# Row maxima of two steps turned and sent as one, engine orders rewritten, the last down product in two column halves

## The chip, the cores and the metric

One core of one Trainium2 chip runs the whole program. The metric is device time in microseconds (us), the median of several executions; lower is better. The engines are TensorE (matmuls), VectorE, ScalarE, GpSimd (POOL in the profile) and SyncE (SP), which here only issues transfers.

## What is computed

A cross-attention layer and then a feed-forward layer, each on a normalized input and each with a residual, for 4 batches of 256 tokens of 256 features in float32:

```python
# xattn: 32 heads of 8 features, keys and values from a context of 256 x 128
q = (layernorm(x) @ Wq); k, v = split(ctx @ Wkv)
q, k = axial_rope(q, pos), axial_rope(k, pos)
w = softmax(q k^T / sqrt(8)); x = x + (w v) @ Wout + bout
# ffn
h = layernorm(x)
shared = square(relu(h @ up_w)) @ down_w            # 256 -> 1024 -> 256
moe = (h @ expert_weight) * sum(top2(h @ gate_w))
x = x + layernorm(shared + moe) * gamma + beta
```

## The kernel before

**Steps.** Attention is done in 32 steps M = 0 to 31. A step is one batch b = M // 8, one tile t of 128 queries and one of four head groups m; it holds 8 heads: four row strips i of 32 rows (a strip of TensorE's array each) times two halves s. For each step:

1. *Plain scores* S(M, i): matmuls with the queries on the partitions, 128 x 512 in one PSUM bank. VectorE reduces them to the negated row maximum of each head (`rd.M.i`, L769, into `mneg`).
2. *Turning the maxima.* From step 4 on (`PLAIN = 4`), GpSimd splits them into a rounded and a rest part (`mh.M`, L553 and L554, into `mnat`), TensorE transposes them (`MT.M`, L862), ScalarE copies them out of PSUM (`aMT.M`, L575, into `mT`) and SyncE sends them into free rows of `qstack` (`sM.M`, L482). Steps 0 to 3 do the same without the split.
3. *Transposed scores* ST(M, i): the same product with the keys on the partitions, in which the sent rows subtract the maximum (L902). ScalarE takes the exponential (`ex.M.i`, L649, into `probs`).
4. `PV.M`: 32 matmuls of values with probabilities (L988); VectorE turns the result back (`pT.M`, L775).

After four steps a tile of queries is whole: `do.u` divides by the sums (L782, L786: two products with both operands in SBUF) and transposes, `W.u` is the output projection, `dW.u` adds the residual, `bn2`, `rs2`, `nm2` normalize, `x2T` transposes, `E.u` is expert and gate. The feed-forward up products `up0` to `up3` run over pairs of tiles; `aup` is the relu (ScalarE), `sq` the square (L398). `dna.u` and `dnb.u` are the two halves, over the inner dimension, of the down product of tile u (L1029, 8 matmuls of 256 columns each); `dy.u` adds the expert part (L821), `bn3.u` takes mean and variance (L687, L688), `rs3.u` is the power on GpSimd (L520 adds epsilon, L521), `yg.u` and `fin.u` finish (L830, L837), `out.u` stores.

**Before the first step** come, for each batch, the transposes of context and x (`cT`, `xT`), of the sine table (`TR`), the projections `K`, `V`, `Q`, the rotary products on VectorE (`dK`, `dQ`: two products with a PSUM operand) and their sums (`pad`), the high and low parts (`hi`, `lo`), and sends that spread them by head (`sc`) into `kstack` and `qstack`.

**Order.** There is no scheduler at run time. Five strings, `PE_ORDER` to `SP_ORDER`, write out the order of every engine; each item waits on semaphores for what it needs, and all behind it in its engine's order waits too. `PE_ORDER` also gives each item its PSUM bank behind `@`, eight in all. `B.x.y` is a burst: half x of the transposed scores (half k belongs to step (k-1)//2) interleaved with half y of the plain scores. `SS.M` and `TT.M` are all the plain or all the transposed scores of one step. `id.3` is filler: three transposes of the identity whose result nobody reads. There are 29 of these (87 transposes), 17 of them before the first scores `SS.0`.

The lines the change edits most:

```python
NPROBS, NNEG = 4, 3
mneg = [sb(f"mneg{i}", [P, HG, 2]) for i in range(NNEG)]
mnat = [sb(f"mnat{i}", [P, HG, 2, 2]) for i in range(2)]
mT = [sb(f"mT{i}", [2 * HG * 2, P], f32r) for i in range(2)]
```

Of the kernel before, what the change touches and what calls it, by code (L numbers as in the profile page):

```python
# [12 lines left out]
B.11.17@4260 B.12.18@7135 PV.4@2 B.14.20@6157 MT.7@4 W.0@0 MT.8@3 B.13.19@4217 PV.5@6 B.15.21@5023 B.16.22@7416
id.3@2 MT.9@2 PV.6@5 B.17.23@0762 PV.7@4 B.18.24@3150 B.19.25@6724 MT.10@3 id.3@5 x2T.0@5 PV.8@1 B.20.26@0632
MT.11@5 E.0@7 B.21.27@6251 PV.9@0 B.22.28@4325 MT.12@6 W.1@1 B.23.29@0765 B.24.30@3241 PV.10@0 MT.13@5 B.25.31@7421
PV.11@3 B.26.32@5640 MT.14@7 V.2@1 x2T.1@3 B.28.34@5726 PV.12@4 B.27.33@1056 B.29.35@3274 MT.15@5 up1.0@1 MT.16@2
B.30.36@6457 up0.0@0 cT.3@3 B.31.37@2547 E.1@1 MT.17@6 B.32.38@0753 PV.13@6 PV.14@4 B.33.39@0513 B.34.40@7624
PV.15@1 B.35.41@0526 W.2@3 K.3@4 MT.18@0 B.36.42@2561 V.3@0 up3.0@1 MT.19@2 B.37.43@3047 up2.0@6 MT.20@5
B.38.44@2401 PV.17@3 PV.16@7 B.39.45@6504 dna.0@7 B.40.46@4523 dnb.0 MT.21@0 B.41.47@1546 PV.18@3 PV.19@0
B.42.48@2756 W.3@1 MT.22@4 B.44.50@0375 PV.20@2 B.43.49@1634 dna.1@7 MT.23@0 dnb.1 MT.24@3 B.45.51@6542 B.46.52@0137  # L20
W.4@2 x2T.2@5 B.47.53@0413 PV.21@2 B.48.54@5761 E.2@4 MT.25@0 x2T.3@2 B.49.55@3576 PV.22@2 B.50.56@1065 MT.26@3
E.3@2 x2T.4@4 B.51.57@7360 PV.23@1 PV.24@5 B.52.58@3047 B.53.59@6125 MT.27@4 up0.1@0 MT.28@3 B.54.60@7451 PV.25@6
# [6 lines left out]
bn1.0.0 bn1.0.1 ang nm1.0.0 nm1.0.1 bn1.1.0 dK.k.0 pad.k.0 dQ.q.0.0 pad.q.0.0 bn1.2.0 nm1.1.0 dQ.q.0.1 bn1.3.0
rd.0.3 rd.0.1 rd.0.2 rd.1.2 rd.0.0 rd.1.0 rd.1.3 rd.1.1 dQ.q.1.0 dK.k.1 rd.2.1 rd.2.3 rd.2.0 rd.2.2 rd.3.3 rd.3.0  # L30
rd.3.2 rd.3.1 dQ.q.2.0 dK.k.2 rd.4.3 rd.4.2 rd.4.0 rd.4.1 pT.0 rd.5.3 rd.5.2 rd.5.1 rd.5.0 rd.6.2 pad.q.2.0 pad.k.2
rd.6.0 rd.6.1 dQ.q.3.0 pT.1 rd.6.3 pT.2 rd.7.2 rd.7.3 pT.3 rd.7.0 rd.7.1 do.0 rd.8.2 rd.8.1 rd.8.3 rd.8.0 pT.4
rd.9.1 rd.9.0 dW.0 rd.9.3 rd.9.2 pT.5 rd.10.2 bn2.0 rd.10.1 rd.10.3 rd.10.0 pT.6 rd.11.2 rd.11.3 pT.7 rd.11.0
rd.11.1 rd.12.2 do.1 rd.12.1 pT.8 rd.12.3 rd.12.0 rd.13.2 rd.13.3 dE.0 pT.9 rd.13.1 rd.13.0 dW.1 rd.14.3 rd.14.0
rd.14.1 rd.14.2 bn2.1 pT.10 rd.15.3 pT.11 nm2.1 rd.15.2 rd.15.0 rd.15.1 rd.16.1 rd.16.0 pT.12 rd.16.2 rd.16.3
rd.17.3 rd.17.2 rd.17.0 rd.17.1 do.2 rd.18.3 dE.1 rd.18.2 rd.18.0 rd.18.1 pT.13 pT.14 rd.19.2 rd.19.0 rd.19.3
rd.19.1 rd.20.2 rd.20.3 pT.15 rd.20.1 dW.2 dK.k.3 rd.20.0 rd.21.2 sq0.0 bn2.2 rd.21.3 rd.21.0 lo.k.3 pT.16 rd.22.3
sq2.0 pT.17 rd.22.2 rd.21.1 do.3 rd.22.1 rd.22.0 dy.0 rd.23.3 bn3.0 rd.23.2 pT.19 pT.18 rd.23.0 dW.3 rd.23.1 rd.24.0
bn2.3 rd.24.2 rd.24.1 rd.24.3 pT.20 do.4 nm2.2 dy.1 rd.25.3 rd.25.2 rd.25.0 dW.4 rd.25.1 rd.26.2 bn2.4 pT.21 rd.26.3
rd.26.0 rd.26.1 rd.27.3 dE.2 pT.22 rd.27.2 rd.27.0 yg.0 rd.27.1 dE.3 rd.28.3 rd.28.2 pT.23 pT.24 rd.28.0 rd.28.1  # L40
rd.29.3 rd.29.2 rd.29.1 rd.29.0 pT.25 rd.30.0 rd.30.1 do.5 rd.30.3 rd.31.2 rd.30.2 rd.31.3 sq1.1 dW.5 bn2.5 fin.0
rd.31.0 rd.31.1 bn3.1 pT.27 pT.26 do.6 sq2.1 dy.2 bn3.2 pT.31 yg.1 dW.6 fin.1 pT.30 pT.28 dy.3 dE.4 pT.29 sq0.2 do.7
# [4 lines left out]
ldx.0.0 ldpos probe ldwq ldc.1 ldx.2.0 sin.0 acT.0 aTR.0 axT.0.0 sin.1 axT.0.1 stackk.0 sc.q.0.0.7 acT.1 ldexpert.0
hi.k.0 aV.0 aTR.2 hi.q.0.1 sc.q.0.1.0 sc.k.0.3 axT.1.0 aTR.1 exptab sc.q.0.1.5 sc.q.0.1.4 aMT.0 sc.k.0.5 aMT.1 aV.1
# [18 lines left out]
lo.q.0.1 nm1.2.0 pad.k.1 pad.q.1.0 nm1.3.0 lo.q.1.0 stackq.1 xb.0 lo.k.1 mh.4 stackq.3 stackq.2 mh.5 mh.6 mh.7
lo.k.2 mh.8 mh.9 lo.q.2.0 rs2.0 mh.10 nm2.0 pad.q.3.0 mh.11 xb.1 mh.12 xb.2 mh.13 mh.14 rs2.1 mh.15 mh.16 x2b.0
mh.17 lo.q.3.0 sq1.0 mh.18 mh.19 pad.k.3 mh.20 sq3.0 mh.21 rs2.2 mh.22 rs2.3 mh.23 mh.24 nm2.3 mh.25 rs2.4 rs3.0
nm2.4 mh.26 mh.27 mh.28 mh.29 xb.3 sq0.1 mh.30 rs2.5 mh.31 rs3.1 x2b.1 nm2.5 sq3.1 x2b.4 rs2.6 x2b.3 nm2.6 x2b.2  # L70
rs3.3 rs2.7 rs3.2 x2b.6 sq0.3 x2b.5 x2b.7 rs3.4 sq2.3 rs3.5 rs3.6 rs3.7
# [985 lines left out]
```

## Time and profile before

| | |
|---|---|
| median of 3 executions | 197.28 us (196.78 to 197.56) |
| the profiled execution, whole | 197.1 us |
| its span, first to last instruction | 195.3 us |
| TensorE busy | 184.3 us (94%), 2455 matmuls |
| VectorE busy | 153.0 us (78%) |
| ScalarE busy | 107.9 us (55%) |
| GpSimd busy | 87.3 us (45%) |
| mean granted TensorE clock | 0.995 |

The span leaves out 1.8 us of launch and end. A matmul's time in the profile includes its latency, so TensorE reads as busy when matmuls follow each other closely; start to start is the better measure. Engines overlap; a busy share over the whole span mixes stretches in which different engines set the pace.

### The profile page before, as it was taken

What the parts mean: (1) busy time and instruction counts of PE and PEld (TensorE: products, weight loads), DVE (VectorE), ACT (ScalarE), POOL (GpSimd) and SP (SyncE); (2) the same over time, 40 slices, a digit from 0 to 9 for tenths busy, and PEclk for the clock granted to TensorE, in tenths of its full rate; (3) what the DMA queues carried; (4) which work ended last, traced back from release to release, by engine and by line L of the source; (5) the groups of instructions that cost most, each with busy time, mean ns of one, the idle gap of its engine ahead of it and who ended that gap; (6) DMA issues with size and microseconds to landing.
All of it is one profiled execution on the core that took longest, in us unless ns stands there. A gap on an engine that the chain in (4) does not pass through costs nothing.

```text
span 195.3 us, 6203 instructions
## 1 busy us (share of the span) xinstructions
PE 184.3 (94%) x2455; PEld 154.4 (79%) x2455; DVE 153.0 (78%) x347; ACT 107.9 (55%) x228; POOL 87.3 (45%) x167
## 2 busy tenths in 40 slices
PE   6799999999989999999999999998999999999990
PEld 6798798877767778788788778877888888888870
DVE  2898989999999999697889889979780257732793
ACT  3384576758777688775835558776272703113300
POOL 5987699923185423510502236105273003844431
PEclk9999999999999999999999999999999999999997
DMA  5628453661136330131470000000000000000006
GB/s 156 222 63 228 117 168 84 165 164 31 60 83 194 87 86 7 32 112 30 125 204 5 5 3 3 8 3 4 2 5 5 3 0 0 3 0 0 0 2 215
DMA packets 14245, 13.11 MB, mean 67 GB/s; under 512 B 2344, under 2 KB 13448, under 8 KB 14216
## 3 DMA queue, kind: packets, MB, share of 16 engines
q1 hardware_dynamic: 9288, 9.03, 15.9%
q10 hardware_dynamic: 4928, 3.69, 7.0%
q8 instruction: 19, 0.31, 0.6%
q14 instruction: 10, 0.08, 0.2%
HBM read 5.13 MB, written 1.05 MB: 32 GB/s over the span
## 4 chain that ended last, share of the span: by engine, by line
PE 82%; DMA 6%; DVE 6%; issue 2%; ACT 1%; SPq 1%; POOLq 0%; ACTq 0%; POOL 0%; DVEq 0%
PE ps L868 27%; PE ps L1029 15%; PE ps L988 14%; PE ps L902 13%; PE ps L893 7%; PE ps L862 5%; DMA qstack<-mT 3%; PE ps L931 2%; DVE mneg L769 2%; DMA x_sb<-in_x 2%; DMA qstack<-rotated_q 1%; ACT probs L649 1%; SPq L369 1%; DVE stats L687 1%; DVE by_cos_k L753 0%
## 5 line engine op out<-in xcount | busy, mean ns | idle before, releaser
L769 DVE TENSOR_REDUCE mneg<-ps 128x2 f32<-128x512 f32 x128 | 80.8, 677 | 7.5 <-PE ps L893 6.8
L649 ACT ACTIVATE probs<-ps 128x512 f32<-128x512 f32 x128 | 69.9, 593 | 24.7 <-PE ps L902 24.4
L902 PEld LDWEIGHTS ps<-qstack,kstack 32*128 32x128 f32 x576 | 34.3, 185 | 12.1 <-issue 10.6
L902 PE MATMUL ps<-qstack,kstack 32*128 32x128 f32 x576 | 42.4, 283 | 0.7 <-DMA qstack<-mT 0.6
L893 PE MATMUL ps<-kstack,qstack 32*128 32x256 f32 x288 | 35.6, 345 | 0.2 <-DMA qstack<-rotated_q 0.2
L988 PE MATMUL ps<-probs,vaug 128*32 128x128 f32 x1024 | 32.7, 275 | 0.7 <-ACT probs L649 0.4
L868 PE MATMUL ps<-x2nT,up 128*128 128x256 f32 x128 | 29.8, 383 | 0.6 <-DVE mneg L769 0.5
L1029 PE MATMUL ps<-down,trig 128*128 128x256 f32 x128 | 29.7, 383 | 0.0
L988 PEld LDWEIGHTS ps<-probs,vaug 128*32 128x32 f32 x1024 | 26.5, 110 | 3.1 <-issue 0.7
L553 POOL TENSOR_SCALAR mnat<-mneg 128x8 fp32r<-128x8 f32 x28 | 5.6, 202 | 51.8 <-DVE mneg L769 51.5
L868 PEld LDWEIGHTS ps<-x2nT,up 128*128 128x128 f32 x128 | 23.8, 190 | 4.1 <-DVE mneg L769 0.9
L1029 PEld LDWEIGHTS ps<-down,trig 128*128 128x128 f32 x128 | 23.6, 190 | 3.7 <-issue 0.5
L893 PEld LDWEIGHTS ps<-kstack,qstack 32*128 32x128 f32 x288 | 22.3, 183 | 0.9 <-issue 0.6
L520 POOL TENSOR_SCALAR var_eps<-mv 128x1 f32<-128x1 f32 (+1 forms) x21 | 5.3, 251 | 34.2 <-DVE mv L688 33.9
L674 ACT ACTIVATE whole<-ps 128x512 f32<-128x512 f32 x16 | 9.2, 598 | 11.7 <-PE ps L868 11.7
L398 DVE TENSOR_TENSOR trig<-whole 128x512 f32<-128x512 f32 x10 | 8.2, 840 | 9.4 <-ACT whole L674 9.4
L931 PE MATMUL ps<-ident 128*128 128x128 f32 x87 | 13.5, 302 | 1.8 <-POOL ident L505 1.7
L521 POOL TENSOR_TENSOR rstd<-var_eps,neg_half 128x1 f32<-128x1 f32 (+1 forms) x21 | 12.7, 607 | 1.7
L931 PEld LDWEIGHTS ps<-ident 128*128 128x128 f32 x87 | 11.3, 158 | 2.6 <-POOL ident L505 1.7
L775 DVE STREAM_TRANSPOSE by_query<-ps 128x128 f32<-128x128 f32 x32 | 9.4, 301 | 4.6 <-PE ps L988 4.5
L575 ACT ACTIVATE mT<-ps 16x128 fp32r<-16x128 f32 x28 | 7.3, 259 | 8.0 <-PE ps L862 7.6
L575 ACT ACTIVATE x2nT<-ps 128x256 f32<-128x256 f32 x8 | 3.1, 383 | 11.9 <-PE ps L862 11.9
(94 smaller groups left out, 242.2 us busy)
## 6 DMA issues: line engine op xcount, KB each, us to landing
kstack<-hi_k SPq DMA_DIRECT2D x9, 128.0 KB, 2.9
up<-in_L_ffn_up_w SPq DMA_DIRECT2D x2, 512.0 KB, 4.1
result<-x_sb SPq DMA_DIRECT2D x8, 128.0 KB, 1.9
kstack<-hi_k ACTq DMA_DIRECT2D x7, 128.0 KB, 2.9
qstack<-hi_q SPq DMA_DIRECT2D x7, 128.0 KB, 2.5
kstack<-lo_k SPq DMA_DIRECT2D x6, 128.0 KB, 2.5
down<-in_L_ffn_down_w SPq DMA_DIRECT2D x3, 256.0 KB, 3.0
qstack<-lo_q SPq DMA_DIRECT2D x5, 128.0 KB, 2.7
```

Source lines behind the costliest of these rows:

```text
L521: pool.tensor_tensor(rstd[:, i, a:z], var_eps[:, i, a:z], neg_half[:, 0:z - a], ALU.pow)\
L575: emptied(act.activation(to, of, ACT.Copy), e)
L649: act.activation(probs[M % NPROBS][:, i, :, :, :], bg(("ST", M, i))[:].rearrange("p (s t n) -> p s t n", s=2, t=T), ACT.Exp, scale=SCALE). ...
L769: emptied(dve.tensor_reduce(mneg[M % NNEG][:, i, :], bg(("S", M, i))[:].rearrange("p (s k) -> p s k", s=2), AX.X, ALU.max, negate=True), ( ...
L775: emptied(dve.transpose(by_query[M // NM % 2][:, M % NM, :], bg(("PV", M))[:, 0:P]), ("PV", M))
L862: ins = pe.transpose(bg(e)[0:rows, at:at + P], block_, ident[:])
L868: ins = pe.matmul(to, lhs[k], rhs[k], start=(k == 0), stop=(k == len(lhs) - 1))
L893: return pe.matmul(bg(("S", M, i))[:, s * N:(s + 1) * N], q, k, start=(s == 0), stop=(s == 1))
L902: return pe.matmul(bg(("ST", M, i))[:, at:at + P], keys[:, tile(k)], queries, start=(s == 0 and k == 0), stop=(s == 1 and k == 1))
L931: pe.transpose(ps[to][:, 0:P], ident[:], ident[:])
L988: ins = pe.matmul(bg(e)[strip(i), 0:P], vaug[b % 2][:, k, NM * i + m, 2 * HD * s:2 * HD * s + Q], probs[M % NPROBS][:, i, s, k, :], start= ...
L1029: ins = pe.matmul(bg(("dn", u))[:, 0:D], inner[:, f, tile(u % T)], down[:, f, :], start=(f == 0), stop=(f == FT - 1))
```

## The change

1. *Pairs.* From step 4 on, the maxima of steps M and M + 1 (M even) go into one tile `mneg2`, and `mh`, `MT`, `aMT` and `sM` exist for even M alone: 14 each instead of 28. The transpose has 32 columns of maxima instead of 16, the copy and the send 32 rows instead of 16. So that the two steps' rows lie at one stride in `qstack`, the head groups are taken in the order 0, 2, 1, 3. `mh.M` waits for the last reduction of both steps.
2. *Orders.* All five strings are rewritten. Before `SS.0` TensorE now does K.1, V.1, TR.1, TR.3 and xT.1.0 too, and has 7 filler items instead of 17; after it 9 instead of 12. `SS.6` and `TT.28` come in for bursts; plain scores run eight halves ahead of transposed ones instead of six. On VectorE, bn1.2.0 comes before dK.k.0; pad.q.2.0 and pad.k.2 move to GpSimd; sq1.0, sq0.1, sq0.3, sq2.3, lo.q.3.0 and nm2.3 to nm2.6 come to VectorE, and sq0.0, sq1.1, sq0.2, sq2.1, sq2.2 and nm2.2 go to GpSimd. xb.1 stands before rs2.0.
3. *Last down product.* For u = 7 the product is made in columns 0 to 127 and 128 to 255, in two banks, each half with its own signal (`first_columns`). `dy.7` and the statistics are done by half, the two statistics are merged, and VectorE adds the epsilon itself. On TensorE the end was `dna.6 dnb.6 dna.7 dnb.7` and is now `dna.7 dna.6 dnb.6 dnb.7`.

```diff
-id.3@1 MT.6@1 id.3@4 ... B.12.18@7135 PV.4@2 B.14.20@6157 MT.7@4 W.0@0 MT.8@3 B.13.19@4217 PV.5@6
+MT.6@4 id.3@1 B.9.17@1657 B.10.18@3024 W.0@5 id.3@1 B.11.19@1234 B.12.20@6705 PV.4@1 B.13.21@3247
+id.3@5 id.3@5 B.14.22@5603 MT.8@7 PV.5@4 B.15.23@7123 B.16.24@6045 PV.6@1 B.17.25@2364
+B.18.26@7051 PV.7@2 B.19.27@4310 MT.10@5 V.2@2 x2T.0@7 B.20.28@1540 PV.8@6 E.0@2 B.21.29@7430
...
+    def turned(M):
+        return M if M < PLAIN else M - M % 2
+    LAST_RD = {turned(e[1]): ("S",) + e[1:] for e in dve_order if e[0] == "rd"}
...
+        part_stats = sb("part_stats", [P, 2, 6])
+        mneg2 = [sb(f"mneg2_{i}", [P, HG, 4]) for i in range(NNEG)]
+        mnat = [sb(f"mnat{i}", [P, HG, 2, 4]) for i in range(2)]
+        mT = [sb(f"mT{i}", [2 * HG * 4, P], f32r) for i in range(2)]
...
+        def parts_of_y(u):
+            if u < U - 1:
+                return [(("dn", u), slice(0, D))]
+            return [(("dn", u), slice(0, D // 2)), (("dn_last",), slice(D // 2, D))]
...
         def place(M):
-            return M // (T * NM), M // NM % T, M % NM
+            return M // (T * NM), M // NM % T, (0, 2, 1, 3)[M % NM]
...
                 elif what == "sM":
-                        to, of = qstack[b][MROW::Q // 2], mT[M % 2][:].bitcast(f32)
-                    sp.dma_start(to[:, m::NM, tile(t)].bitcast(f32), of).then_inc(m_sent[M % 2], 16)
+                        sp.dma_start(qstack[b][MROW::Q // 2, m::NM // 2, tile(t)].bitcast(f32),
+                                     mT[M // 2 % 2][:].bitcast(f32)).then_inc(m2_sent[M // 2 % 2], 16)
...
                 elif what == "rd":
+                        pair = M // 2
+                        to = mneg2[pair % NNEG][:, i, M % 2::2]
+                        if pair >= PLAIN // 2 + NNEG and ("pair", pair) not in split:
+                            dve.wait_ge(mnat_ready, NTH["mh", 2 * (pair - NNEG)])
...
                 elif what == "dy":
+                    for of, c in parts_of_y(u):
+                        if c.stop < D:
+                            dve.wait_ge(first_columns, 1)
+                        else:
+                            filled(dve, ("dn", u))
+                        emptied(dve.tensor_tensor(y[u % 2][:, c], bg(of)[:, c], moe[u % 2][:, c], ALU.add), of)
+                        if c.stop < D:
+                            taken(dve, of)
+                            dve.bn_stats(part_stats[:, 0, :], y[u % 2][:, c])
...
                 elif what == "bn3":
+                        link(dve.bn_stats(part_stats[:, 1, :], y[u % 2][:, c]))
+                        link(dve.bn_aggr(mv[:, 2, u, :], part_stats[:].rearrange("p n s -> p (n s)")))
+                        dve.tensor_scalar(var_eps[:, 2, u:u + 1], mv[:, 2, u, 1:2], EPS, None, ALU.add)\
+                            .then_inc(mv_ready[2], 1)
```

## Rows read from the trace of the kernel before

**Rows 1.** Busy time by stretch: stretch, its length, then each engine's busy us.

```profile
16.06:74.00 57.94, 56.76 (x973) 46.91 (x977) 55.65 (x111) 39.59 (x87) 34.69 (x55) 1.00 0.43 119
74.00:143.00 69.00, 67.21 (x1026) 54.78 (x1020) 59.37 (x127) 44.95 (x98) 21.15 (x53) 1.00 0.14 38
```

**Rows 2.** The same for the filler's line alone, TensorE and its weight loads.

```profile
16.06:71.70 55.64, 5.41 (x36) 3.94 (x36) 1.00 0.44 123
71.70:190.01 118.31, 0.00 (x0) 0.00 (x0) 1.00 0.08 23
```

**Rows 3.** TensorE in order of time: start, us, line, operation, count.

```profile
71.70 0.28 PE L862 MATMUL ps<-ident,mnat 128*16 128x128 f32 x1
71.81 1.03 PE L868 MATMUL ps<-wkv,cT 128*128 128x256 f32 x4
...
78.11 0.27 PE L862 MATMUL ps<-ident,mnat 128*16 128x128 f32 x1
78.31 0.32 PE L902 MATMUL ps<-qstack,kstack 32*128 32x128 f32 x2
```

**Rows 4.** VectorE in order of time, end of step 15.

```profile
71.76 0.48 DVE L416 SCALAR_TENSOR_TENSOR x2n<-x_sb,mv,rstd 128x256 f32<-128x256 f32 x1
72.16 3.07 DVE L769 TENSOR_REDUCE mneg<-ps 128x2 f32<-128x512 f32 x5
```

**Rows 5.** All engines in order of time, the last 13 us.

```profile
182.97 7.20 PE L1029 MATMUL ps<-down,trig 128*128 128x256 f32 x32
...
189.66 3.81 SPq L486 DMA_DIRECT2D result<-x_sb  x8
190.21 0.43 DVE L821 TENSOR_TENSOR y<-ps,moe 128x256 f32<-128x256 f32 x1
...
192.42 0.48 DVE L837 SCALAR_TENSOR_TENSOR x_sb<-y,rstd,x_sb 128x256 f32<-128x256 f32 x1 [0.52 <-POOL rstd L521]
```

**Rows 6.** The chain that ended last: start, us, what.

```profile
13.26 2.67 DMA qstack<-rotated_q
16.06 2.01 PE ps L893 x32
...
55.30 3.37 DMA qstack<-mT
```

**Rows 7.** VectorE in order of time, four places before 41 us.

```profile
17.32 1.29 DVE L769 TENSOR_REDUCE mneg<-ps 128x2 f32<-128x512 f32 x2 [0.66 <-PE ps L893]
...
23.36 0.68 DVE L753 TENSOR_TENSOR by_cos_k<-ps,table 128x512 f32<-128x512 f32 x1
...
38.98 0.41 DVE L348 TENSOR_TENSOR rotated_q<-by_cos_q,by_sin_q 128x256 f32<-128x256 f32 x1
...
40.33 1.27 DVE L769 TENSOR_REDUCE mneg<-ps 128x2 f32<-128x512 f32 x2
```

**Rows 8.** A group of the page: busy us and mean ns, then idle before.

```profile
L775 DVE STREAM_TRANSPOSE by_query<-ps 128x128 f32<-128x128 f32 x32 | 9.4, 301 | 4.6 <-PE ps L988 4.5
```

**Rows 9.** All engines in order of time, around do.0 and do.1.

```profile
47.10 0.50 DVE L786 TENSOR_TENSOR attn<-by_query,rden 128x128 f32<-128x128 f32 x2
...
60.09 1.28 POOL L536 TENSOR_TENSOR x_sb<-x_sb,bout_sb 128x512 f32<-128x512 f32 x1
60.30 1.43 DVE L786 TENSOR_TENSOR attn<-by_query,rden 128x128 f32<-128x128 f32 x2
```

**Rows 10.** VectorE's waits from 17.3 to 74.05: us in total, times, longest.

```profile
DVE mneg L769 <- PE ps L893: 1.5, 3, 0.7
```

**Rows 11.** TensorE in order of time: the start, and around the transpose MT.9.

```profile
7.98 0.44 PE L862 MATMUL ps<-ident,xn 128*128 128x128 f32 x2 [1.03 <-DVE xn L416]
...
54.62 0.27 PE L862 MATMUL ps<-ident,mnat 128*16 128x128 f32 x1
...
58.71 0.33 PE L902 MATMUL ps<-qstack,kstack 32*128 32x128 f32 x2 [0.62 <-DMA qstack<-mT]
```

**Rows 12.** The page's granted clock in 40 slices, tenths of full speed.

```profile
PEclk9999999999999999999999999999999999999997
```

More of the change, by code:

```diff
@@ L13 @@
[L13 to L22, printed above, removed]
@@ L27 @@
+x2T.7@6 dna.4@2 E.7@4 up0.3@7 dnb.4 up1.3@6 dnb.5 up3.3@7 up2.3@6 dna.7@10 dna.6@3 dnb.6 dnb.7
 """
 DVE_ORDER = """
[L29 to L42, printed above, removed]
@@ L43 @@
-bn2.6 yg.2 sq1.2 sq2.2 sq3.2 dW.7 bn2.7 dE.5 bn3.3 nm2.7 fin.2 dy.4 sq1.3 bn3.4 yg.3 yg.4 sq3.3 dE.6 fin.3 fin.4
-dy.5 bn3.5 yg.5 dE.7 dy.6 bn3.6 yg.6 fin.5 fin.6 dy.7 bn3.7 yg.7 fin.7
+bn1.0.0 bn1.0.1 ang nm1.0.1 nm1.0.0 bn1.1.0 bn1.2.0 dK.k.0 pad.k.0 dQ.q.0.0 pad.q.0.0 bn1.3.0 nm1.1.0 dQ.q.0.1
+dK.k.1 rd.0.3 rd.0.0 rd.0.2 rd.0.1 dQ.q.1.0 rd.1.1 rd.1.2 rd.1.3 rd.2.1 rd.2.3 rd.1.0 rd.2.2 rd.2.0 dQ.q.2.0 rd.3.3
+rd.3.2 rd.3.0 rd.3.1 dK.k.2 rd.4.2 rd.4.3 rd.4.1 rd.4.0 pT.0 rd.5.3 rd.5.2 rd.5.0 rd.5.1 dQ.q.3.0 rd.7.2 rd.7.3
@@ L45 @@
+pT.27 pT.26 do.6 bn2.5 dW.6 fin.0 nm2.5 dy.2 bn3.2 bn2.6 nm2.6 pT.29 sq1.2 pT.31 fin.1 pT.28 dy.3 pT.30 do.7 dW.7
+bn2.7 dE.4 nm2.7 dE.6 sq3.2 yg.2 bn3.3 dE.5 yg.3 fin.3 fin.2 dE.7 dy.5 sq1.3 sq0.3 dy.4 bn3.4 bn3.5 sq2.3 sq3.3 yg.5
+yg.4 fin.4 fin.5 dy.6 bn3.6 yg.6 dy.7 bn3.7 fin.6 yg.7 fin.7
 """
 ACT_ORDER = """
[L47 to L48 removed]
@@ L67 @@
[L67 to L71, printed above, removed]
+vconst.0 ident stackq.1 rs1.0.0 rs1.0.1 wpermk stackk.1 wpermq stackq.0 rs1.2.0 rs1.1.0 lo.k.0 vconst.1 pad.q.0.1
@@ L294, in xattn_ffn_kernel @@
         m_sent = [sem(f"m_sent{i}") for i in range(2)]
+        m2_sent = [sem(f"m2_sent{i}") for i in range(2)]
         attn_ready = sem("attn_ready")
@@ L667, in _ @@
                             ("E", u))
+                elif what in ("sq0", "sq1", "sq2", "sq3"):
+                    square(act, e, True)
                 elif what in ("aup0", "aup1", "aup2", "aup3"):
@@ L1026, in _ @@
                         once(ld_down, 64)
-                        begin(("dn", u))
-                    for f in range(2 * groups[0], 2 * groups[-1] + 2):
-                        ins = pe.matmul(bg(("dn", u))[:, 0:D], inner[:, f, tile(u % T)], down[:, f, :],
-                                        start=(f == 0), stop=(f == FT - 1))
-                    if what == "dnb":
-                        ins.then_inc(bg_full, 1)
+                    for to, c in parts_of_y(u):
+                        if what == "dna":
+                            begin(to)
+                        for f in range(2 * groups[0], 2 * groups[-1] + 2):
+                            ins = pe.matmul(bg(to)[:, c], inner[:, f, tile(u % T)], down[:, f, c],
+                                            start=(f == 0), stop=(f == FT - 1))
+                        if what == "dnb":
+                            ins.then_inc(bg_full if c.stop == D else first_columns, 1)
 _INS = ["x", "ctx_1024", "fside_BxSx2_0", "L0_xattn_Wq", "L0_xattn_Wkv", "L0_xattn_Wout", "L0_xattn_bout",
```

157 lines of the change are left out of this document (95 added, 62 removed).

## The prediction, made before the kernel ran

> **What bounds the kernel now.** First the busy time of two long stretches [rows 1]: TensorE is busy 56.76 of 57.94 and 67.21 of 69.00 us, so its own work is the first suspect. VectorE is busy 55.65 us of the first, but 59.37 of the second. Read together: up to about 74 us VectorE sets the pace and TensorE is kept full partly with filler, then TensorE does. The filler shows it: 36 filler transposes lie between 16.06 and 71.70, none later [rows 2]. I cut the kernel at TensorE's burst B.26.32, whose successor MT.14 starts at 71.70 [rows 3], and at the reduction that reads its last scores: the third of the five from 72.16, started at a pitch of 0.60 and ended at 74.04 (72.16 + 2 x 0.60 + 0.68) [rows 4]. VectorE picks up the last down product at 190.21 [rows 5]; from 71.70 on that is 118.5 us with TensorE full. The rest, 5.1 us, is the tail.
>
> **The start.** The first burst waits for the send of the turned queries (13.26 + 2.67) and runs at 16.06; the first reduction is at 17.32 [rows 6, 7]. The new VectorE order puts bn1.2.0 (two pairs of statistics, about 1.1) ahead of the first key products, where the engine had some 0.4 us free, and the sine table is needed first; I put the send and both starts 0.8 later: burst 16.9, first reduction 18.15. In return VectorE has done K.1's two products before the first reduction (1.20: two starts 0.60 apart from 23.36 [rows 7]), and TensorE has done K.1, V.1, TR.1, TR.3 and xT.1.0 before its first burst: two items of four 256-column matmuls at 0.216 (32 in 7.20 us, the last with its own latency [rows 5]) and three of four transposes at 0.11, together 3.1 us. Bounds of the shift: 0 to 1.3.
>
> **VectorE up to the cut.** Now it ends at 74.04. Changes: start +0.83; K.1's products moved ahead -1.20; pad.q.2.0 and pad.k.2 go to GpSimd, -1.35 (38.98 to 40.33 [rows 7]); pT.10, pT.11 and nm2.1 now come after the last reduction of step 15, -0.9 (0.40 from 71.76 to 72.16 [rows 4], and two turns whose busy time is 0.30 each, less overlap [rows 8]); do.1's two products took 1.43 beside GpSimd's addition of 1.28 that began at 60.09, where do.0's took 0.50 [rows 9]. The new POOL order has that addition (xb.1) long before, so -0.9. Sum: 70.5. VectorE's three waits for scores in this stretch are 1.5 us in all [rows 10]; the new order has less other TensorE work between the early bursts, and I take half of it as recovered (bounds: none, all). Cut at 69.75, lag from TensorE's burst as now (74.04 - 71.70 = 2.34): TensorE ends B.24.32, which holds the same scores now, at 67.4. TensorE's own work would allow an earlier end, so VectorE sets this one.
>
> The Trainium skill, SBUF — State Buffer, section Who interferes with whom, says that a VectorE instruction with two SBUF inputs contends with a GpSimd instruction that reads SBUF, and a reduction does not. The trace agrees for do.1; by that rule the moved pads cost the reductions, which read PSUM, nothing, and the sum stays as it is.
>
> **TensorE after the cut.** Counted from the order lists, what is left behind the cut is almost the same as before: two more PVs (32 matmuls, 1.0 each) and one more pair of transposed score halves (0.6), against V.2 done already (-0.88) and nine MT instead of eighteen. An MT costs 0.11 when a 128-row weight load follows (71.70 to 71.81) and 0.20 when a burst follows (78.11 to 78.31) [rows 3]; at the middle, 0.16, nine are -1.4. Sum +0.3. Pick-up of the last product: 67.4 + 118.5 + 0.3 = 186.2, 4.0 us earlier. VectorE gets sq1.0, lo.q.3.0 and most of nm2 here, some 1.5 us; it hides in the 9.6 us that it has free in this stretch [rows 1]. Without that cover it would cost 1.5.
>
> **The pairing itself.** The wider transpose, copy (32 rows for 16) and 8 KB send go by instruction, so I cost each as now; 14 of each go. SyncE loses 14 waits and issues; what queues behind the fewer sM are head stacks of later batches, needed many bursts later. The price is a wait: an even step is turned only when the odd step has been reduced. On GpSimd lo, pad and xb queue behind mh; on TensorE the next bursts queue behind MT. The order lets plain scores run ahead by eight halves instead of six, which is that one step. From transpose to readers it takes now about 4.1 us (54.62 to 58.71, of which the send is 3.37, and TensorE stood 0.62) [rows 6, 11]. In the new order PV.5, two bursts and PV.6 lie between MT.8 and its reader: 3.2 us, so 0.9 is waited; behind MT.10 3.7, 0.4; behind the others 4.7 or more, nothing. Both waits fall where VectorE sets the pace, so they cost nothing beyond the sum; with that cover gone, 1.3.
>
> **The tail.** The half products are 32 matmuls of 128 columns for 16 of 256: no change by columns. But the new order computes dn.6 just before: its last matmul lies 8 x 0.216 = 1.7 us before the end, and dy.6, bn3.6 and yg.6 fill VectorE until then. So the first half waits for VectorE, not VectorE for it. Then two half additions and two half statistics (0.3 each, estimated from 0.43 at full width [rows 5]), the merge 0.2 and the epsilon 0.2, the power on GpSimd 0.6, while fin.6 and yg.7 take 0.9. fin.7 starts about 2.4 after the pick-up, where it is 2.21 now (192.42 - 190.21). SyncE's eight sends end at 193.47, right behind fin.7 (192.90) [rows 5], and will again. I take +0.2 (bounds -0.5, +0.5).
>
> **Sum.** 4.0 - 0.2 = 3.8 us off. The profiled execution took 197.1 (span 195.3 and 1.8 around it): 193.3. Its median is 0.2 higher, 197.28: 193.5.
>
> **Rivals.**
> *TensorE's work alone sets the end.* From 16.06 to 190.21 are 174.15 us. Take off 3.1 moved ahead, 14 MT (2.2) and three of twelve filler groups (1.1): 167.75, from 16.9: 184.65, less 5.6. With the tail 191.9. For it: TensorE full in every stretch. Against: VectorE has only 2.3 us free before 74. Chance 0.18.
> *VectorE loses at the start what it saves.* The shift is 1.3, no wait is recovered and new ones appear at the pairs (1.3): about 2 us less than forecast, 195.5. For it: the start is a chain of single operations across five engines, with GpSimd nearly full before 40. Chance 0.15.
> *Slower: the pairs hold TensorE.* Place: MT.8 to MT.30, in TensorE's order, waiting for the second step's reduction, then the send. Point from which it decides: with 14 pairs, 3.8 us are gone when each holds TensorE 0.27 more on average; at 0.35 it is 1 us slower, 198.3. For it: the one such wait now is 0.62. Against: only two distances are shorter than 4.1. Chance 0.09.
> *The clock falls.* 39 filler transposes go, and the early waits stand bare. The granted clock is full in every slice but the last [rows 12], also across the 1.03 us in which TensorE waited before 7.98 [rows 11]. If it were 1.2 GHz while the first keys and queries are computed, some 3 us of matmuls would take twice as long, half of it on the path: 1.5 dearer, 195.0. Chance 0.05. The Trainium skill, TensorE: Matmul & The Clock Gate, section What's actually happening, says that an idle array falls to the lower rate; by it alone filler that goes could cost time, and no run here has shown it yet.
> *The edits cancel.* Pairs and orders change nothing on the path but the two stretches' bookkeeping: within 0.5%, 197.2. Chance 0.05.
>
> **Chances.** Forecast 0.48 (own range 192.4 to 194.7), others as given. Below 1 us (0.5%) one could not tell a change of this kernel from none. Faster 0.85: forecast, TensorE alone, clock and nearly all of the second rival. Same 0.06, slower 0.09. The range takes in the first two rivals and the bounds above (best 191.3: the start unshifted -0.8, all waits recovered -0.75, tail -0.7; worst 196.3: start 0.5, waits 0.75 and 1.3, tail 0.3): 191.3 to 196.3.
>
> **What would show it.** The first burst near 16.9 and the first reduction near 18.2; do.1 at 0.5 for its two products; 14 sends of mT; step 15's last reduction near 69.8 and B.24.32 ending near 67.4; from there 118.8 us to the last product; waits of TensorE on mT's send behind MT.8 and MT.10 alone; fin.7 2.4 us after the pick-up; the clock full. It is wrong if VectorE reaches step 15 later than 71.5, if TensorE's bare waits after the cut exceed 3 us, or if a slice of the clock is below 9.

## The result and the profile after

The changed kernel is 1.1% slower: 199.19 us, median of 4 executions (198.68 to 201.16), against 197.22 (196.78 to 197.56) for the kernel before beside it. The ratio is 1.0114 [1.0077, 1.0151]; all 95% intervals of this document are given so. The forecast was 193.5, and its range ended at 196.3. The profiled execution took 198.68 with a span of 196.6.

The start went as hoped or better, the middle did not. Busy time by stretch first, as in [rows 1]; the first two lines answer to them, the others cut the time up to step 15 more finely.

```profile
16.33:74.00 57.67, 54.38 (x911) 43.11 (x914) 52.68 (x104) 36.42 (x78) 30.89 (x44) 0.97 0.45 128
74.00:143.00 69.00, 67.70 (x980) 55.25 (x981) 59.41 (x126) 43.20 (x90) 17.78 (x35) 1.00 0.10 29
17.62:36.66 19.04, 18.99 (x240) 15.02 (x240) 18.53 (x31) 11.93 (x27) 14.09 (x16) 1.00 0.47 128
36.66:50.00 13.34, 10.27 (x186) 8.02 (x185) 9.24 (x20) 4.37 (x10) 6.97 (x9) 0.87 0.40 111
50.00:70.89 20.89, 20.73 (x391) 16.64 (x389) 20.66 (x45) 16.85 (x37) 7.53 (x15) 1.00 0.52 155
17.62:73.00 55.38, 52.09 (x876) 41.52 (x880) 50.53 (x99) 34.64 (x75) 29.11 (x40) 0.97 0.45 130
```

What VectorE lost before the end of step 15 lies between 36.66 and 50.00 (the end of the kernel loses too, as shown below): it works 9.24 of 13.34 us there, TensorE 10.27, and the granted clock averages 0.87, so part of the stretch ran at 1.2 GHz and not at 2.4. Before and behind it both engines are full. The last line gives the account used below: from the first reduction to the last one of step 15 VectorE is busy for 50.53 of 55.38 us. The page's clock row shows the same place, slice 9, where [rows 12] had none:

```profile
PEclk9999999969999999999999999999999999999997
```

The waits of this stretch, 17 to 74 us: engine and what it waited for, us in total, times, longest. VectorE's single line answers to [rows 10].

```profile
PE ps L946 <- DMA qstack<-mT_plain: 1.9, 1, 1.9
...
DVE mneg L797 <- PE ps L934: 4.0, 3, 2.3
```

`mT_plain` is the tile of the single steps, 0 to 3. The waited transfer is thus not one of the 14 paired ones, on which nobody waits: it is `sM.3`. SyncE's queue in order of time, of the kernel after:

```profile
27.89 0.58 SPq L397 DMA_DIRECT2D qstack<-hi_q  x1
29.31 0.57 SPq L397 DMA_DIRECT2D qstack<-lo_q  x1
29.93 2.45 SPq L397 DMA_DIRECT2D qstack<-hi_q  x2
32.42 1.23 SPq L464 DMA_DIRECT2D wout<-in_L_xattn_Wout  x2
33.70 0.60 SPq L397 DMA_DIRECT2D qstack<-hi_q  x1
34.34 0.57 SPq L493 DMA_DIRECT2D qstack<-mT_plain  x1
```

Five query sends of batch 1 (the lines with `hi_q` and `lo_q`) and the two loads stand ahead of `sM.3`, which is the last line. The same queue of the kernel before, where the two loads of `wout` had been issued earlier and `sM.3` stood ahead of SyncE's query sends of batch 1:

```profile
31.95 0.58 SPq L482 DMA_DIRECT2D qstack<-mT_plain  x1
32.98 0.58 SPq L384 DMA_DIRECT2D qstack<-lo_q  x1
```

The chain that ended last runs through it, as [rows 6] did through other things: GpSimd's `lo_q` of batch 1, SyncE's issues, then a landing of 5.17 us.

```profile
28.04 1.25 POOL lo_q L369
...
30.57 1.81 SPq L397
...
34.34 5.17 DMA qstack<-mT_plain
```

TensorE in order of time, from the first burst to the cut:

```profile
16.33 1.20 PE L934 MATMUL ps<-kstack,qstack 32*128 32x256 f32 x16
...
37.32 0.29 PE L903 MATMUL ps<-ident,mnat 128*32 128x128 f32 x1 [0.40 <-POOL mnat L570]
39.55 0.38 PE L946 MATMUL ps<-qstack,kstack 32*128 32x128 f32 x2 [1.95 <-DMA qstack<-mT_plain]
...
41.84 1.94 PE L1032 MATMUL ps<-probs,vaug 128*32 128x128 f32 x32
...
70.89 1.08 PE L1032 MATMUL ps<-probs,vaug 128*32 128x128 f32 x32
```

TensorE stands 1.95 us before B.7.15, and the products of PV.1 behind it take 1.94 where such a group took 1.0: the clock fell after the wait. B.24.32 ends at 70.89, 0.8 earlier than its counterpart in [rows 3] and not 4.3. VectorE in order of time, which answers to [rows 7, 4, 9]:

```profile
17.62 1.29 DVE L797 TENSOR_REDUCE mneg<-ps 128x2 f32<-128x512 f32 x2
...
40.55 1.29 DVE L797 TENSOR_REDUCE mneg<-ps 128x2 f32<-128x512 f32 x2 [2.30 <-PE ps L934]
...
65.65 0.52 DVE L813 TENSOR_TENSOR attn<-by_query,rden 128x128 f32<-128x128 f32 x2
...
71.15 1.85 DVE L797 TENSOR_REDUCE mneg<-ps 128x2 f32<-128x512 f32 x3
```

The end, all engines, answers to [rows 5]. SyncE's last transfer is issued at 193.56 and takes 2.6 us to land. The first two lines are the last down products of tiles 7 and 6, from `dna.7` on.

```profile
182.92 1.05 PE L1075 MATMUL ps<-down,trig 128*128 128x128 f32 x8
184.19 6.40 PE L1075 MATMUL ps<-down,trig 128*128 128x128 f32 x40 [0.22 <-ACT moe L687]
...
190.55 0.28 DVE L852 TENSOR_TENSOR y<-ps,moe 128x128 f32<-128x128 f32 x1
190.87 0.29 DVE L855 BATCH_NORM_STATS2 part_stats<-y 128x6 f32<-128x128 f32 x1
191.08 0.27 DVE L852 TENSOR_TENSOR y<-ps,moe 128x128 f32<-128x128 f32 x1
...
193.05 0.48 DVE L878 SCALAR_TENSOR_TENSOR x_sb<-y,rstd,x_sb 128x256 f32<-128x256 f32 x1
```

### The profile page after: what moved, and what is told of

It reads as the page before. It is cut to its first block, busy times and chain, and to the rows that moved or that the text cites. A ratio compares the mean times of both kernels' runs of the same rounds, so it can differ in the third digit from the quotient of the medians.

```text
span 196.6 us, 6005 instructions
## 1 busy us (share of the span) xinstructions
PE 182.6 (93%) x2418; PEld 151.1 (77%) x2418; DVE 151.8 (77%) x349; ACT 104.6 (53%) x214; POOL 78.9 (40%) x139
## 4 chain that ended last, share of the span: by engine, by line
PE 70%; DVE 12%; DMA 4%; POOL 4%; issue 4%; SPq 2%; ACTq 1%; ACT 1%; POOLq 0%; DVEq 0%
PE ps L909 25%; PE ps L1032 13%; PE ps L1075 13%; PE ps L946 10%; PE ps L934 5%; DVE mneg L797 4%; PE ps L903 3%; DMA qstack<-mT_plain 3%; SPq L397 2%; DMA x_sb<-in_x 1%; DVE stats L710 1%; POOL x_sb L552 1%; DVE xn L430 1%; POOL xn L435 1%; POOL lo_q L369 1%
## 5 line engine op out<-in xcount | busy, mean ns | idle before, releaser
L670 ACT ACTIVATE probs<-ps 128x512 f32<-128x512 f32 x128 | 68.7, 596 | 21.1 <-PE ps L946 20.9
L934 PE MATMUL ps<-kstack,qstack 32*128 32x256 f32 x288 | 36.7, 351 | 0.2 <-DVE mneg L797 0.2
L1075 PE MATMUL ps<-down,trig 128*128 128x256 f32 (+1 forms) x144 | 30.2, 358 | 0.2 <-ACT moe L687 0.2
L1075 PEld LDWEIGHTS ps<-down,trig 128*128 128x128 f32 x144 | 24.6, 190 | 3.3 <-ACT moe L687 0.4
L569 POOL TENSOR_SCALAR mnat<-mneg 128x16 fp32r<-128x16 f32 x14 | 3.0, 214 | 56.0 <-DVE mneg L797 56.0
L975 PE MATMUL ps<-ident 128*128 128x128 f32 x48 | 8.5, 323 | 2.7 <-POOL ident L520 2.7
L591 ACT ACTIVATE mT<-ps 32x128 fp32r<-32x128 f32 x14 | 3.6, 260 | 13.1 <-PE ps L903 13.1
L909 PE MATMUL ps<-wout,attnT 128*128 128x256 f32 x32 | 8.5, 389 | 1.0 <-DVE mneg L797 1.0
L411 POOL TENSOR_TENSOR trig<-whole 128x512 f32<-128x512 f32 x7 | 7.3, 1040 | 5.3 <-ACT whole L697 5.3
L975 PEld LDWEIGHTS ps<-ident 128*128 128x128 f32 x48 | 6.9, 170 | 3.2 <-POOL ident L520 2.7
```

Of the source, the lines that this page charges most:

```text
L411: ins = eng.activation(to, h, ACT.Square) if on_act else eng.tensor_tensor(to, h, h, ALU.mult)
L670: act.activation(probs[M % NPROBS][:, i, :, :, :], bg(("ST", M, i))[:].rearrange("p (s t n) -> p s t n", s=2, t=T), ACT.Exp, scale=SCALE). ...
L909: ins = pe.matmul(to, lhs[k], rhs[k], start=(k == 0), stop=(k == len(lhs) - 1))
L934: return pe.matmul(bg(("S", M, i))[:, s * N:(s + 1) * N], q, k, start=(s == 0), stop=(s == 1))
L975: pe.transpose(ps[to][:, 0:P], ident[:], ident[:])
L1075: ins = pe.matmul(bg(to)[:, c], inner[:, f, tile(u % T)], down[:, f, c], start=(f == 0), stop=(f == FT - 1))
```

## The experiments

Theory A: the move of `sM.3` in SyncE's order costs all of the loss and more, by a late landing, a stop of TensorE and a lower clock. Rival B: the clock falls because filler was taken out. Rival C: the pairs themselves cost. Rival D: the halved last product costs. Twelve kernels were run; none leaves out work that the result needs. The medians of the kernel before in the three lots were 197.14, 197.16 and 197.4; each ratio is to its own lot.

### `sM.3` back ahead of the `wout` loads

```diff
-sM.1 sM.2 sc.q.1.0.1 sc.q.1.0.5 sc.q.1.0.3 sc.q.1.0.0 ldwout sc.q.1.0.2 sM.3 sc.q.1.0.4
+sM.1 sM.2 sc.q.1.0.1 sc.q.1.0.5 sc.q.1.0.3 sc.q.1.0.0 sM.3 sc.q.1.0.2 sc.q.1.0.4 ldwout
```

> Theory A: the loss sits at step 3's send. It is issued at 34.34, behind four query sends and the two loads of wout, lands 5.2 us later, and TensorE stands 1.9 us before B.7.15; then the granted clock is at 1.2 GHz for 3.4 us. With that send ahead of the wout loads and of sc.q.1.0.2, it is issued near 33.7 and lands in 3 us: B.7.15 starts near 37.5 instead of 39.55, the clock stays full, and the kernel is 3 to 4 us faster than the changed one, about 195.5 us, 1.5 to 2 us under the kernel before. Rival B: GpSimd and the later query sends (hi.q.2.0, lo.q.2.0) are as late, and take over the wait: under 1 us faster, about 198.5 us. Rival C: the clock falls because filler went, not by this wait: clock still at half for some 3 us, about 197.3 us.

196.13 us (10 executions, ratio 0.9961 [0.9923, 0.9999]), 3.06 less than the changed kernel. Two items in one string turn slower into slightly faster than before, if only just beyond the interval. SyncE, then TensorE, in order of time:

```profile
34.03 0.57 SPq L493 DMA_DIRECT2D qstack<-mT_plain  x1
...
35.86 1.28 SPq L464 DMA_DIRECT2D wout<-in_L_xattn_Wout  x2
```

```profile
37.67 0.29 PE L903 MATMUL ps<-ident,mnat 128*32 128x128 f32 x1 [0.40 <-POOL mnat L570]
37.88 0.38 PE L946 MATMUL ps<-qstack,kstack 32*128 32x128 f32 x2
...
39.62 1.08 PE L1032 MATMUL ps<-probs,vaug 128*32 128x128 f32 x32
```

The send is issued only 0.31 earlier (34.03 for 34.34), but its reader runs at 37.88 without a wait: it had landed within 3.85 us, not 5.17. By the trace's times of the semaphore that tells of its landing it took 1.64 (to 35.67). So the larger part is not the place in the order but what is being transferred ahead of it: with the two loads just ahead the same send takes 4.9 to 5.2 us in the four kernels that do so (the changed one, the mirror below, and the variants with filler and with the whole product), and 1.6 to 1.8 in the six that send it before them. This profiled execution runs 0.34 later from its start (first reduction at 17.96 for 17.62), so what B.7.15 gains, 1.67, is 2.0 against the start, and the burst B.9.17, 3.06 earlier (45.16 for 48.22), gains 3.4: 2.0 of the wait and 1.4 of the clock, as PV.1 takes 1.08 and not 1.94. B.24.32 ends at 68.56. Theory A holds. The clock did not stay full in every execution: of the ten, three have a mean granted clock of 0.977 to 0.988, the others of 0.992 or more; all four of the changed kernel lie at 0.977 to 0.988, and 30 of 31 of the kernel before at 0.992 or more.

### The same move made in the kernel before

```diff
-sM.1 ldup.1 ldwout sM.2 ldvec.2 sM.3 sc.q.1.0.5 sc.q.1.0.2 sc.q.1.0.3 sc.q.1.0.4
+sM.1 ldup.1 sM.2 ldvec.2 sc.q.1.0.5 sc.q.1.0.2 sc.q.1.0.3 ldwout sc.q.1.0.4 sM.3
```

> The mirror: the kernel before, with step 3's send put behind five query sends and the wout loads, as in the changed one. It goes out at 31.95 now; behind them it would near 36.5 and land about 40, where B.7.13 runs at 37.38 now. Theory A: TensorE waits there, the scores of step 3 free the key stack later, and the kernel is 2 to 4 us slower than before, about 200 us, with a stretch of half clock in many executions. If a late send is caught up later (rival: VectorE sets the pace and has score banks in store), under 0.7 us slower, 197.6 us.

205.01 us (203.54 to 205.44; ratio 1.0382 [1.0335, 1.0428]): 7.6 more, well past what was expected. SyncE and TensorE in order of time, then the clock row:

```profile
34.81 1.24 SPq L450 DMA_DIRECT2D wout<-in_L_xattn_Wout  x2
36.09 0.59 SPq L384 DMA_DIRECT2D qstack<-lo_q  x1
36.73 0.57 SPq L482 DMA_DIRECT2D qstack<-mT_plain  x1
```

```profile
42.01 0.58 PE L902 MATMUL ps<-qstack,kstack 32*128 32x128 f32 x2 [4.67 <-DMA qstack<-mT_plain]
```

```profile
PEclk9999999957999999999999999999999999999998
```

Again the send stands behind both loads of `wout` and one head stack and its reader starts 5.3 us after its issue (36.73 to 42.01). TensorE stands 4.67 us; and the stretch 41 to 48 has a mean granted clock of 0.52, so nearly all of it ran at 1.2 GHz. So the kernel before was as exposed to this send as the changed one. The wait is 4.67 of the 7.6; the rest, 2.9, is of the size that 7 us at about half clock cost. I had expected a wait of some 2.6 (a landing near 40 for a reader at 37.38).

### Filler into the gap, and filler out of the kernel before

```diff
-Q.3.0@6 MT.4@2 B.7.15@3451
+Q.3.0@6 MT.4@2 id.3@3 id.3@3 id.3@3 id.3@3 id.3@3 B.7.15@3451
```

> The changed kernel with 15 filler transposes (1.65 us) in the wait before B.7.15, nothing else. Theory A: the wait stays (B.7.15 near 39.6), but the clock holds, so B.8.16 and PV.1 take 0.9 and 1.0 us instead of 1.5 and 1.9: about 1.5 us faster, 197.7 us. If the low clock comes from a longer stretch than this wait, the clock still falls and nothing is gained: 199.2 us.

198.61 us (197.83 to 201.45; 1.0072 [1.0044, 1.0100]), 0.6 less than the changed kernel, with intervals that overlap. PV.1 now takes 1.08, but in the profiled execution (199.3) the clock fell later. Its clock row, and its busy time from 46 to 52 (mean clock 0.74):

```profile
PEclk9999999999799999999999999999999999999998
```

```profile
46.00:52.00 6.00, 5.02 (x51) 3.81 (x55) 4.06 (x9) 2.84 (x6) 0.00 (x0) 0.74 0.50 157
```

There the four matmuls of W.0 take 1.92, which take 1.10 in `e1_sm3`. So in this execution the stop was filled and the fall came 8 us later. It is not the usual case: six of the ten executions have a mean clock of 0.994 or more, and took 197.8 to 199.0 (median 198.1), which is near the 197.7 expected for a clock that holds; the other four lie at 0.987 and 0.988, in the range of the changed kernel's. The filler thus kept the clock up in most executions, and what it cannot remove is the wait. The other side of rival B is the kernel before without all twelve filler items behind SS.0:

```diff
-... SS.0@1346 SS.1@5270 id.3@6 xT.1.0@6 ... xT.2.0@4 id.3@5 id.3@5 B.1.7@5623 ...
+... SS.0@1346 SS.1@5270 xT.1.0@6 ... xT.2.0@4 B.1.7@5623 ...
```

> The kernel before without the twelve filler groups (36 transposes) behind its first scores, nothing else. If filler holds the clock, it falls to 1.2 GHz for a stretch between 35 and 60 us and the kernel is 1 to 2 us slower than before, 198.7 us. If the filler lies only in waits and the clock does not need it, the same time, 197.1 us. If the filler itself delays VectorE's pace, up to 1 us faster.

197.44 us (11 executions, one of them at 599.91; 1.0015 [0.9998, 1.0033]), with no slice of the clock below 9 ahead of the last. The filler neither costs nor buys anything there, and its absence alone does not take the clock down; rival B falls in that form. `e3_filler` shows the other half: filler in the one long stop does hold the clock in most executions, but most of the loss is the late send itself.

### Turning step 3 earlier still

```diff
-ex.1.0 ex.1.3 ex.1.2 aMT.3          ... PV.0@7 B.4.10@0416 MT.3@5
+ex.1.0 aMT.3 ex.1.3 ex.1.2          ... PV.0@7 MT.3@5 B.4.10@0416
```

> As the run before, and step 3's maxima also turned ahead of B.4.10 and copied ahead of ex.1.3, so that the send can go near 32 to 33.7. Theory A: if the send was still late in the run before, another 0.3 to 1 us off, about 195 us; if TensorE then waits for MT.4 (VectorE's reduction of step 5) at 37.3 anyway, the same as the run before. Rival B: as the changed kernel.

This is on top of `e1_sm3`. It missed: 197.22 us (1.0023 [0.9991, 1.0056]), 1.1 more than `e1_sm3`. In the profiled execution (198.29) `sM.3` goes out at 32.63 and nobody waits for it, but B.9.17 comes 1.15 later (46.31 for 45.16), as TensorE waits 0.9 for the first paired send, and slices 10 and 11 of the clock are at 8. That wait need not be this edit's, as it stands in `e5_both` too, which lacks the edit (below): the landing of that send takes 2.0 us in `e1_sm3`, 3.2 here and 3.3 in `e5_both`. Nor does the fall of the clock explain the loss: six of the ten executions have a mean clock of 0.993 or more and still took 196.85 to 197.26. Why an earlier transpose delays what follows was not settled.

### The last down product whole

```diff
-            if u < U - 1:
+            if True:
                 return [(("dn", u), slice(0, D))]
...
-up2.3@6 dna.7@10 dna.6@3 dnb.6 dnb.7
+up2.3@6 dna.7@1 dna.6@3 dnb.6 dnb.7
```

The statistics are whole again too, and GpSimd adds the epsilon.

> The changed kernel with the last down product whole (256 columns, one bank, GpSimd adds epsilon), the same orders else. The halves cost TensorE 0.4 us of waiting for a bank that moe's reading of E.6 frees and 0.15 in weight loads, and bring VectorE nothing because it is busy with dy.6 to yg.6: 0.4 to 0.8 us faster than the changed kernel, about 198.6 us. If the halves help the tail as meant: 0.3 to 0.5 us slower, 199.6 us.

197.94 us (197.0 to 201.6; 1.0048 [1.0017, 1.0079]). By the medians the halves cost 1.25 and not the 0.4 to 0.8 expected. The end, TensorE and then VectorE:

```profile
182.67 7.07 PE L1075 MATMUL ps<-down,trig 128*128 128x256 f32 x32
...
189.88 0.42 DVE L852 TENSOR_TENSOR y<-ps,moe 128x256 f32<-128x256 f32 x1
...
192.29 0.48 DVE L878 SCALAR_TENSOR_TENSOR x_sb<-y,rstd,x_sb 128x256 f32<-128x256 f32 x1 [0.50 <-DVE y L871]
```

From the pick-up of the last product to fin.7 are 2.41 us here and 2.50 with halves (190.55 to 193.05): the halves do not shorten VectorE's end at all. The last transfer lands 1.7 us after its issue, with halves 2.6. And dna.7 takes 1.73, in halves 2.27, with a stop inside (182.92 to 184.19 for eight matmuls of 128 columns). With `sM.3` back in place as well:

> The send of step 3 ahead of the wout loads and the last down product whole, both on the changed kernel. The two losses lie at opposite ends of the kernel, so they should add: 3.1 and 1.25 us under 199.2, about 194.9 us, 1.1% under the kernel before. If the halves' loss was measured on the low clock's account, only the first counts: 196.1 us.

195.34 us (194.46 to 195.88; 0.9896 [0.9869, 0.9922]): faster than both kernels. Against `e1_sm3` this is 0.65% (0.9896 / 0.9961), as it was from the changed kernel (1.0048 / 1.0114), or about 1.3 us; by the medians it is 0.8 (196.13 to 195.34), less than the 1.25 expected. The two profiles agree better: `dna.7` starts at 180.53 in both, and from there to the end of the span are 13.7 and 12.2 us, as it is 13.7 and 12.2 in the changed kernel and `e4_whole`. So the two costs add, and the halves' is 1.4 in the traces. Of it 0.6 lies ahead of the end of the products (188.21 to 187.60) and 0.8 behind (6.0 to 5.2). The stop inside dna.7 was tried by itself, with the second half in bank 5 and not in bank 0, which waits for `aE.6`:

```diff
-dna.7@10 dna.6@3 dnb.6 dnb.7
+dna.7@15 dna.6@3 dnb.6 dnb.7
```

> The send of step 3 moved, the last product in halves, but its second half in bank 5 (read by dy.5 long before) instead of bank 0 (freed by moe's reading of E.6 only at that time). If the halves' loss is the wait for the bank, TensorE's pause of 0.4 us inside dna.7 goes and the kernel is 0.4 us under the 196.13 us of the run with bank 0; the rest of the halves' cost, 0.8 us in the last store and weight loads, stays: 195.7 us. If the product in halves is itself the cost, no change: 196.1 us.

196.17 us (0.9934 [0.9904, 0.9963]) against 196.13 for `e1_sm3`: the medians show no gain, and the intervals are too wide for one of 0.4. The trace does show it. TensorE, the same stretch as the first line of `e4_whole`:

```profile
182.66 7.19 PE L1075 MATMUL ps<-down,trig 128*128 128x128 f32 x48
```

From `dna.7` to the end of the products are 7.19 us here, 7.67 in the changed kernel (182.92 to 190.59) and 7.07 with the whole product: the bank's wait is 0.5 of the 0.6 lost ahead of that end. Behind it, the last transfer takes 2.6 to 2.7 us to land in all five halved kernels and 1.7 in the whole ones with the changed orders; in the changed kernel 14 of the 16 counts on its semaphore come within 1.72, the last two 0.6 and 0.9 later. The traces of the halved kernels have an 8 KB packet of an instruction queue beside this transfer (0.44 us from 194.40 in the changed kernel), which in `e4_whole` comes at 195.88, when all has landed. Whether it causes the delay was not shown; the cause stays open.

### Small moves on top of the faster kernel

```diff
-Q.3.0@6 MT.4@2 B.7.15@3451 ... MT.6@4 id.3@1 B.9.17@1657
+Q.3.0@6 id.3@2 MT.4@2 B.7.15@3451 ... MT.6@4 id.3@1 id.3@1 B.9.17@1657
```

> As the first run of this set, with six filler transposes where TensorE waits anyway (before MT.4 and before B.9.17). If bare waits let the clock fall in some executions (195.4 to 199.3 us in the ten of the earlier run), these become rarer: same best time, median 0 to 0.5 us lower, fewer executions 1.5 us above the best. If filler has no bearing on it, the same spread and 0.1 to 0.3 us slower.

```diff
-Q.3.0@6 MT.4@2 B.7.15@3451
+Q.3.0@6 B.7.15@3451 MT.4@2
```

> The changed kernel with both repairs (send of step 3 moved, last product whole) and MT.4 behind B.7.15 instead of before it. TensorE then no longer stands 0.45 us for VectorE's reduction of step 5 before a burst that does not need it. 0.3 to 0.5 us faster than 195.3, about 194.9 us; if step 3's send lands no earlier than 37.5, or VectorE sets the pace, the same 195.3 us.

195.28 us (five executions, four of them 195.17 to 195.39, one 211.36 at a mean clock of 0.856; 0.9895 [0.9877, 0.9914]) and 195.26 (194.29 to 195.77; 0.9895 [0.9869, 0.9921]): both the same as `e5_both`. In the second, B.7.15 runs at 36.90 without the 0.4 us that MT.4 had waited, but TensorE then waits 0.84 for the key sends of batch 1 before the plain scores of B.9.17: the wait moved by one place. Both kernels hold the two repairs too. The falls of the clock that `e7_hold` was to make rarer did not occur in `e5_both` either: all five of its executions have a mean clock of 0.993 or more.

### The pairs alone, with the old lead

The changed kernel's code with the five orders of the kernel before: each pair is turned where the odd step's maxima were, and plain scores run six halves ahead, not eight.

```diff
-W.0@0 MT.8@3 B.13.19@4217 PV.5@6 B.15.21@5023 B.16.22@7416 id.3@2 MT.9@2 PV.6@5
+W.0@0 B.13.19@4217 PV.5@6 B.15.21@5023 B.16.22@7416 id.3@2 MT.8@2 PV.6@5
```

> Pairs alone: one turn, copy and send for two steps, in the kernel before's orders and lead of six halves, the last product whole; each pair is turned where the odd step's maxima were. It saves TensorE 14 transposes (2 us), but from the pair's transpose to its first reader lie 0 to 2 us in most places where the send takes 4.1. If the send is then waited for, 1 to 3 us at each of 14 places less what VectorE still finds to do: 15 us or more slower, over 212 us. If the pairing is nearly free, as the sum of my forecast took it, 196 us.

234.74 us (229.17 to 235.75, at mean clocks of 0.936 down to 0.894). The waits of the whole span, from an execution at 0.907:

```profile
DVE mneg L798 <- PE ps L935: 30.8, 26, 4.1
...
PE ps L947 <- DMA qstack<-mT: 17.7, 9, 2.9
```

Nine pairs stop TensorE for 2 us each (17.7 / 9), and the clock is below full in many slices. Rival C is therefore a true mechanism, which the changed kernel's orders take away: there no instruction waits for a paired send. That the lead of eight halves does it, and not another of the moves, was not tried by itself.

### GpSimd's addition out of do.1's way, in the kernel before

```diff
-lo.q.2.0 rs2.0 mh.10 nm2.0 pad.q.3.0 mh.11 xb.1 mh.12
+lo.q.2.0 xb.1 rs2.0 mh.10 nm2.0 pad.q.3.0 mh.11 mh.12
```

> The kernel before with GpSimd's addition xb.1 before rs2.0 instead of after mh.11, so that it no longer runs beside do.1. do.1's two products should take 0.50 instead of 1.43 us. If VectorE sets the pace up to 74 us and nothing else does, 0.9 us faster, 196.2 us. If TensorE catches up only in part, 0.3 to 0.6 us faster. If VectorE's pace is not the bound there, or xb.1 now holds back mh.10: 197.1 us.

196.55 us (12 executions, one of them at 302.14; 0.9951 [0.9928, 0.9974]): 0.85 less, from one item moved. All engines in order of time:

```profile
54.92 1.28 POOL L536 TENSOR_TENSOR x_sb<-x_sb,bout_sb 128x512 f32<-128x512 f32 x1
...
60.00 0.71 DVE L786 TENSOR_TENSOR attn<-by_query,rden 128x128 f32<-128x128 f32 x2
```

The two products take 0.71 where they took 1.43 beside the addition [rows 9], and step 15's last reduction ends 1.02 earlier (73.02). It is not 0.50, and GpSimd has another addition of two SBUF operands, of batch 3's queries, beside the first product (59.63, 0.73 us). The Trainium skill, SBUF — State Buffer, Who interferes with whom, says that a VectorE instruction with two SBUF inputs contends with a GpSimd instruction that reads SBUF. The trace agrees in both places, and the run adds the price on the whole kernel.

## Why the prediction was wrong

The step that failed is one clause in the part on the pairing: "SyncE loses 14 waits and issues; what queues behind the fewer sM are head stacks of later batches, needed many bursts later." It looks at what stands behind the `sM`, not at what an `sM` itself is put behind. The diff moved `sM.3` behind five head stacks of batch 1 and the two `wout` loads. The slack was to be had from the trace before: issued 31.95, read at about 37.4. A landing of 3.4 us [rows 6] leaves room for 2 us of delay, and the second of those sends could not go before GpSimd's `lo.q.1.0`. The runs showed 2.4 us of delay in the issue (34.34) and 1.8 more in the landing (5.17), of which TensorE stood 1.95, and then a stretch at 1.2 GHz; taking both back gave 3.06 us. Little of it is the place in the queue: in `e5_both` the same send goes out 0.66 earlier (33.68), as soon as ScalarE's copy of the maxima is done (33.66). The other 3.5 us of its landing go with the loads ahead of it.

Step by step:

- **Start.** Forecast burst 16.9 and reduction 18.15; measured 16.33 and 17.62. I took 0.8 for the shift, it was 0.3.
- **VectorE's work.** Busy time from the first reduction to the end of step 15 is 50.53, in `e5_both` 50.69. My terms implied 50.74: 69.75 - 18.15, less 0.86, the idle time there now (56.72 - 55.11) minus the 0.75 recovered. K.1, pads, turns and do.1 (0.52 for its two products) were sized well.
- **VectorE's waits.** The term that was mis-sized. I let 0.75 be recovered and bounded it by "none, all", with no bound for a new wait. Measured idle time is 4.85 (55.38 - 50.53), 4.0 more than forecast. Step 15 ended at 73.00, not 69.75: 4.0, less 0.5 from the start, less 0.2 of work.
- **After the cut.** 119.65 (70.89 to 190.54) for 118.8. With the last product whole, 119.0 in `e5_both` (68.57 to 187.60): the bookkeeping of TensorE was right, the halves were not free. I had them at no change "by columns"; they waited 0.5 for a bank.
- **Pairs.** Fourteen sends of `mT` (16 KB each, twice the size before), nobody waiting for one, also not behind MT.8 and MT.10, where I had waits of 0.9 and 0.4. With `sM.3` repaired one wait of 0.85 appears, behind MT.4, where I had none (below). That the orders must give the pairs more lead was right in kind.
- **Tail.** I took +0.2. From the end of the products it is 6.0 us for 5.3. fin.7 came 2.50 after the pick-up, as said (2.4), but the last landing took 2.6 where it was 1.9 in the trace before, and I had not priced a landing at all.
- **Rivals.** *The clock falls* (0.05) came true, but not there: I looked for it at the first keys, where filler was taken out, and it fell behind a bare stop at 39.55. I had taken the 1.03 us stop of [rows 11] as proof that stops do no harm. *VectorE loses at the start* named GpSimd's load, which stands in the chain, but the same load is there in `e5_both` and does no harm. *The pairs hold TensorE*, the one rival on the slower side, had the wrong place.

Of the three warning signs that I set, two came true: "if VectorE reaches step 15 later than 71.5" (73.00), and a slice of the clock is at 6.

**What is left of the forecast.** `e5_both` is 1.8 above 193.5. Its VectorE has 2.37 us idle before step 15 (53.06 - 50.69) against 0.86 forecast, the start gives 0.5 back, and the cut is at 68.57 for 67.4; behind it 0.2 is missing. Another 0.4 lies outside its span (195.0 - 192.8 for 1.8). So with the two faults out, the same mechanism gives half of the gain: waits were not recovered by the new order, they stayed. Half of the 1.5 us of idle time too many is the fault of `sM.3` once more, at the first paired send. SyncE and then TensorE of `e5_both`, in order of time:

```profile
39.38 2.53 SPq L397 DMA_DIRECT2D kstack<-hi_k  x4
42.02 0.53 SPq L397 DMA_DIRECT2D kstack<-lo_k  x1
42.59 0.66 SPq L496 DMA_DIRECT2D qstack<-mT  x1
```

```profile
45.89 0.33 PE L946 MATMUL ps<-qstack,kstack 32*128 32x128 f32 x2 [0.85 <-DMA qstack<-mT]
```

The maxima of steps 4 and 5 are copied by 37.91, but their send stands behind five head stacks of batch 1's keys and goes out 4.7 us later; TensorE waits 0.85 for it and VectorE 0.76 for TensorE's scores. In the changed kernel the late `sM.3` hid this, as the reader came later still (48.22). A send of `sM.4` ahead of those stacks was not tried.

## What to carry to other kernels

When a hand-written order is changed, follow each time-critical send by itself: the new issue time from what now stands ahead of it in its queue and from who produces that, then the landing, then the reader's time before, and take the slack from these three. A bare stop of TensorE of 2 us cost 3.1 on the whole kernel here, one of 4.7 cost 7.6, as the clock fell each time. Splitting the last product could not pay here, as the engine that follows was busy when the first half was ready.
